# An attention and expert kernel: routing windows of 8 and 20 heads in place of 16 and 12

### Which function is being tuned?

```
x = x + conv_attention(ctx, ctx, layernorm(x))   # 32 heads of 8 channels, 16 batches, 512 positions
    # for each head: y = causal convolution of all k_i * v_j with the head's taps, plus D * k_i * v_j;
    # out_j = sum over i of y_ij * q_i
x = x + experts(layernorm(x))                    # 4096 rows of 512, 8 experts, top 2
    # router: softmax(x / |x| @ router_w), the two best, their weights normed to 1
    # out = sum over e of weight_e * (x @ Wa[e] @ Wb[e]),  Wa 512 x 128, Wb 128 x 512
```

### What was edited?

The windows hold 8 and 20 heads, so the tiles are 23 and 47. The first window opens at slot 11 (19 before); the second still opens at slot 31. From slot 11 to slot 30 a slot takes one tile, and two where its number leaves a rest of 1 by 4. The turn of the c rows on TensorE stays on up to slot 31 (`ALONE`). The steps through all experts run where a slot has no tile in the B position any more, and the second window's combinations are put between them. The first loads are reordered: taps and D come in one transfer at the head of the SyncE queue, the Toeplitz matrix of head 0 follows there, moments of the first heads are taken in smaller batches, and the weights wa and wb are loaded in alternate slots.

```
-WINDOWS = [16, 12]
+WINDOWS = [8, 20]
 def positions(s):
-    return 8 if s >= H else 6
+    return 8 if s >= H else 6 if s >= opens(NW - 1) else 4 if s % QUAD == 1 else 2
...
 def gathers():
-        while j < DENSE and len(some) < (1 if s <= H else 4) and done_slot(window_of_head(j)) < s:
+        while j < LAST and len(some) < 4 and s > H and done_slot(window_of_head(j)) < s:
...
-    return table
+    return table + [[]] * (SLOTS - len(table)) + [list(range(LAST, DENSE))]
...
 def plan_all():
-            if left and (s >= SLOTS or p % 4 == 1):
+            if left and (s >= SLOTS or p % 2 == 0 and PLAN[s][p][1] is None):
...
+def last_added(d):
+    i = d - DENSE
+    return list(range(min(DENSE, LAST + max(0, 6 * i - 4)), min(DENSE, LAST + 6 * i + 2)))
...
-ALONE = opens(0) + 1
+ALONE = opens(NW - 1) + 1
...
-def batch_count(h):
-    return 1 if h == 0 else 2 if h < 4 else 2 + h // 4
+def batch_count(h):
+    return h + 1 if h < 2 else 3 if h < 4 else 3 + h // 4
...
+            sp.dma_start(taps_mem[:, P:PAD + 1], taps).then_inc(s_taps, 16)
             load_x(0)
...
+            sp.wait_ge(s_padd, 1)
+            sp.dma_start(padded, kp).then_inc(s_padw, 16)
             load_x(1)
+            sp.wait_ge(s_padw, 16)
+            load_toeplitz(0)
...
             def weights(s):
-                n = s - 3
-                if 0 <= n < NB:
+                n, inner = divmod(s - 3, 2)
+                if 0 <= n < NB and inner == 0:
                     sp.dma_start(wa[:, :, n, :], ...)
+                elif 0 <= n < NB:
                     sp.dma_start(wb[:, part], ...)
...
-            act.dma_start(kp[:, P:PAD], taps).then_inc(s_taps, 16)
-            act.dma_start(skips[:], skip).then_inc(s_taps, 16)
-            act.wait_ge(s_padd, 1)
-            act.dma_start(padded, kp).then_inc(s_padw, 16)
             moments1(0, 0)
-            act.wait_ge(s_padw, 16)
-            act.dma_start(toep[:, 0, :], ...).then_inc(s_t[0], 16)
             norm_q(0)
             q_out(0)
-            for h in range(1, 4):
-                moments1(h, 1)
+            moments1(1, 1)
             norm_q(1)
+            for h in range(2, 4):
+                moments1(h, 2)
...
 def all_experts(s):
                     if kind == "H" and i % 2:
                         gate_hidden(d, i // 2)
+                        if i == 3:
+                            for h in last_added(d):
+                                combine(h)
```

More of the change, by code:

```diff
@@ L136, in done_slot @@
     return next(s for s in range(SLOTS) if any(kind == "B" and a == last for kind, a, b in PLAN[s]))
+LAST = FIRST[-1]
 def gathers():
     table, s, j = [], 0, 0
-    while j < DENSE:
+    while j < LAST:
         some = []
-        while j < DENSE and len(some) < (1 if s <= H else 4) and done_slot(window_of_head(j)) < s:
+        while j < LAST and len(some) < 4 and s > H and done_slot(window_of_head(j)) < s:
             some.append(j)
@@ L175 @@
 ALL = plan_all()
-END = max(SLOTS, len(GATHER) + 1, max(s for s, p in ALL) + 1)
+END = max(SLOTS, max(s for s, p in ALL)) + 1
+def last_added(d):
+    i = d - DENSE
+    return list(range(min(DENSE, LAST + max(0, 6 * i - 4)), min(DENSE, LAST + 6 * i + 2)))
 def ended_all(s):
-    return [ALL[s, p][1] for p in range(8) if (s, p) in ALL and ALL[s, p][0] == "O" and ALL[s, p][2] == 3]
+    order = []
+    for p in range(8):
+        kind, d, i = ALL.get((s, p), (None, 0, 0))
+        if kind == "H" and i == 3:
+            order += [(False, h) for h in last_added(d)]
+        elif kind == "O" and i == 3:
+            order.append((True, d))
+    return order
 EARLY = sum(len(some) for some in GATHER[:H + 1])
@@ L212, in batch_count, with build @@
 def batch_count(h):
-    return 1 if h == 0 else 2 if h < 4 else 2 + h // 4
-def build(nc, x_t, x_turned, c_t, c_flat, taps, skip, w_r, w_a, w_b, consts, out_t):
+    return h + 1 if h < 2 else 3 if h < 4 else 3 + h // 4
+def build(nc, x_t, x_turned, c_t, c_flat, taps, w_r, w_a, w_b, consts, out_t):
     padded = nc.dram_tensor("padded_taps", [H, PAD], F32, kind="Internal").ap()
@@ L240, in build @@
         wr, wr_c = sb("wr", [P, NB, E]), sb("wr_centred", [P, NB, E])
-        skips = sb("skips", [H, 1])
         x = sb("x", [P, H, L])
@@ L251, in build @@
         strips = wt[:, :, 0:W0].rearrange("p n (d c) -> p n d c", d=3)
-        kp = wt[0:H].rearrange("p n c -> p (n c)")[:, 0:PAD]
+        taps_mem = wt[0:H].rearrange("p n c -> p (n c)")
+        kp, skips = taps_mem[:, 0:PAD], taps_mem[:, PAD:PAD + 1]
         x2t = sb("x2_turned", [P, NB, CH])
@@ L421, in _ @@
             load_c(0)
+            sp.wait_ge(s_padd, 1)
+            sp.dma_start(padded, kp).then_inc(s_padw, 16)
             load_x(1)
+            sp.wait_ge(s_padw, 16)
+            load_toeplitz(0)
+            load_c_row(1)
             load_c(1)
-            load_c_row(1)
             sp.dma_start(wr[:], w_r.rearrange("(c p) e -> p c e", p=P)).then_inc(s_wr, 16)
@@ L427, in _ @@
             load_x(2)
-            load_x(3)
-            sp.wait_ge(s_padw, 16)
             load_x_turned(0)
-            for h in range(4, 8):
+            for h in range(3, 8):
                 load_x(h)
             def weights(s):
-                n = s - 3
-                if 0 <= n < NB:
+                n, inner = divmod(s - 3, 2)
+                if 0 <= n < NB and inner == 0:
                     sp.dma_start(wa[:, :, n, :], w_a[:, n * P:(n + 1) * P, :].rearrange("e p n -> p e n")).then_inc(s_wa, 16)
+                elif 0 <= n < NB:
                     part = slice(2 * n, 2 * n + 2)
@@ L453, in _ @@
                 weights(s)
-                for p, (kind, a, b) in enumerate(steps_at(s)):
+                for p in range(8):
+                    kind, a, b = steps_at(s)[p] if p < len(steps_at(s)) else (None, None, None)
                     if p == 2 and s + 2 < ALONE:
@@ L469, in _ @@
                 for w in [s - 2] if s < SLOTS else [s - 2, s - 1, s] if s == SLOTS else [s]:
[L470 to L473, removed]
+                    for through, h in ended_all(w):
+                        if through:
+                            store_all(h)
+                        else:
+                            store(h)
+                    if w <= SLOTS:
+                        for h in fetched(w - 1):
+                            store(h)
                 for win in range(NW):
@@ L480, in _ @@
                     ahead += 1
+            for h in last_added(H):
+                store(h)
             sp.wait_ge(s_out, 16 * H)
@@ L532, in _ @@
             nc.gpsimd.memset(zeros[:], 0.0).then_inc(s_set, 1)
-            pool.wait_ge(s_set, 2)
+            nc.gpsimd.memset(rstd1[:, 0:1], 1.0).then_inc(s_set, 1)
+            pool.wait_ge(s_set, 3)
+            power(shift1[:, 0:1], rstd1[:, 0:1], s_set)
+            pool.wait_ge(s_set, 4)
             scale1(0, 1, 1)
-            scale1(1, 4, 2)
+            scale1(1, 2, 2)
+            scale1(2, 4, 3)
             for s in range(END):
@@ L567, in moments1 @@
             def moments1(h, turned):
+                off = xn[:, h, :] if h < XR else junk[:]
                 act.wait_ge(s_x[h % 8], 16 * (h // 8 + 1))
-                if turned:
+                if h >= XR:
                     act.wait_ge(s_qT, turned)
@@ L574, in moments1 @@
                     act.wait_ge(s_dev1, h)
-                nc.scalar.activation(junk[:], x[:, h, :], ACT.Copy, accum_out=total1[:, h:h + 1]).then_inc(s_mo1, 1)
+                nc.scalar.activation(off, x[:, h, :], ACT.Copy, accum_out=total1[:, h:h + 1]).then_inc(s_mo1, 1)
                 act.wait_ge(s_mo1, 2 * h + 1)
@@ L578, in moments1 @@
                 act.wait_ge(s_mo1, 2 * h + 2)
-                nc.scalar.activation(junk[:], x[:, h, :], ACT.Square, bias=nmean1[:, h:h + 1], accum_out=dev1[:, h:h + 1])\
+                nc.scalar.activation(off, x[:, h, :], ACT.Square, bias=nmean1[:, h:h + 1], accum_out=dev1[:, h:h + 1])\
                     .then_inc(s_dev1, 1)
@@ L688, in evacuate @@
                         hidden_out(b)
-            act.dma_start(kp[:, P:PAD], taps).then_inc(s_taps, 16)
-            act.dma_start(skips[:], skip).then_inc(s_taps, 16)
-            act.wait_ge(s_padd, 1)
-            act.dma_start(padded, kp).then_inc(s_padw, 16)
             moments1(0, 0)
-            act.wait_ge(s_padw, 16)
-            act.dma_start(toep[:, 0, :], bass.AP(padded.tensor, 1, [[1, P], [1, L]])).then_inc(s_t[0], 16)
             norm_q(0)
             q_out(0)
-            for h in range(1, 4):
-                moments1(h, 1)
+            moments1(1, 1)
             norm_q(1)
+            for h in range(2, 4):
+                moments1(h, 2)
             for s in range(END):
@@ L1299, in _ @@
             nc.vector.memset(kp[:, 0:P], 0.0)
-            dve.wait_ge(s_taps, 32)
-            nc.vector.tensor_tensor(kp[:, P:P + 1], kp[:, P:P + 1], skips[:], ALU.add).then_inc(s_padd, 1)
+            dve.wait_ge(s_taps, 16)
```

(23 more changed lines are left out.)

### What does the profiler show before the change?

One profiled execution on the slowest core, in us unless ns is written; L12 is line 12 of the kernel. 1 busy time (PEld: TensorE's weight loads), 2 busy tenths in 40 slices (PEclk: granted clock), 3 DMA queues, 4 the chain that ended last, 5 costly groups with the idle time before them and its releaser, 6 DMA issues.

```text
span 709.8 us, 10972 instructions
## 1 busy us (share of the span) xinstructions
PE 640.9 (90%) x3260; PEld 481.7 (68%) x3260; DVE 540.5 (76%) x1078; ACT 337.6 (48%) x877; POOL 178.1 (25%) x184
## 2 busy tenths in 40 slices
PE   3988988888988898789999999999989999999994
PEld 2766766667767677567777778777767766775442
DVE  2799998999999999978888898889887433610147
ACT  4455443444534554255556566455534465564000
POOL 1000053017106303400160006000510077300660
PEclk9999999999999999899999999999999999999998
DMA  8347468226234523764465445444565389984783
GB/s 261 94 133 233 139 187 245 96 84 225 80 96 145 189 91 100 236 185 139 139 239 157 141 137 200 150 141 139 175 219 161 105 300 397 339 288 184 216 285 141
DMA packets 85736, 127.98 MB, mean 180 GB/s; under 512 B 8048, under 2 KB 40432, under 8 KB 85680
## 3 DMA queue, kind: packets, MB, share of 16 engines
q1 hardware_dynamic: 76432, 97.51, 43.2%
q0 software_dynamic: 8960, 29.37, 11.6%
q10 hardware_dynamic: 288, 0.41, 0.3%
HBM read 79.73 MB, written 47.53 MB: 179 GB/s over the span
## 4 chain that ended last, share of the span: by engine, by line
PE 60%; DVE 27%; DMA 6%; issue 5%; SPq 2%; ACT 1%; DVEq 0%; ACTq 0%
PE y L778 25%; PE h_ps L844 8%; PE o_ps L863 7%; DVE weighted L1087 4%; PE y L915 4%; PE y L888 4%; PE xg_ps L826 4%; DVE weighted L1084 4%; DVE pair L1046 2%; DVE qs L1053 2%; PE m_ps L802 2%; DVE weighted L1073 2%; DMA weighted<-in_x_turned_dram 2%; DVE weighted L1089 2%; DVE weighted L1070 2%
## 5 line engine op out<-in xcount | busy, mean ns | idle before, releaser
L778 PE MATMUL y<-pair,toep 128*128 128x320 f32 (+1 forms) x1280 | 345.0, 414 | 18.5 <-DVE weighted L1073 6.8
L778 PEld LDWEIGHTS y<-pair,toep 128*128 128x128 f32 x1280 | 234.1, 193 | 78.4 <-issue 15.8
L487 POOL TENSOR_TENSOR rstd<-ve,minus_half 128x2 f32<-128x2 f32 (+3 forms) x25 | 21.2, 848 | 369.1 <-DVE ve L1009 368.9
L844 PEld LDWEIGHTS h_ps<-wa,xg_turned 128*128 128x128 f32 x560 | 71.1, 193 | 35.3 <-issue 35.3
L1073 DVE TENSOR_TENSOR weighted<-y,qs 128x320 f32<-128x320 f32 x128 | 62.2, 486 | 27.4 <-PE y L778 25.3
L844 PE MATMUL h_ps<-wa,xg_turned 128*128 x560 | 77.1, 281 | 3.4 <-ACT hidden_turned L636 3.1
L512 POOL DMA_INDIRECT sorted_rows<-xn,slot_of x56 | 73.5, 1313 | 23.9 <-issue 14.9
L863 PE MATMUL o_ps<-wb,hidden_turned 128*128 x140 | 73.6, 608 | 0.8 <-ACT hidden_turned L636 0.8
L564 ACT COPY weighted<-weighted 128x288 f32<-128x288 f32 x64 | 28.3, 442 | 91.8 <-DVE weighted L1073 91.8
L1087 DVE TENSOR_TENSOR weighted<-weighted 128x768 f32<-128x768 f32 x64 | 61.3, 958 | 5.9 <-DMA weighted<-in_x_turned_dram 3.7
L1070 DVE TENSOR_TENSOR weighted<-y,qs 128x256 f32<-128x256 f32 x128 | 53.7, 419 | 12.2 <-PE y L778 11.4
(11 more groups left out here) (131 smaller groups left out, 876.5 us busy)
## 6 DMA issues: line engine op xcount, KB each, us to landing
xg<-sorted_rows SPq DMA_DIRECT2D x70, 256.0 KB, 3.6
outputs<-yo SPq DMA_DIRECT2D x70, 256.0 KB, 2.7
c_in<-in_c_t_dram SPq DMA_DIRECT2D x32, 352.0 KB, 4.9
x<-in_x_t_dram SPq DMA_DIRECT2D x32, 256.0 KB, 5.4
weighted<-in_x_turned_dram SPq DMA_DIRECT2D x32, 256.0 KB, 3.3
out_dram<-x SPq DMA_DIRECT2D x32, 256.0 KB, 2.9
toep<-padded_taps SPq DMA_DIRECT2D x31, 256.0 KB, 4.3
sorted_rows<-zeros SPq DMA_DIRECT2D x23, 256.0 KB, 3.9
```

What stands on the lines that cost most here:

```text
L778: product = pe.matmul(y_ps[no % YB][:, 0:hi - lo], toep[:, h % 2, (r - n) * P:(r - n + 1) * P], pair[:, h % 2, n, lo:hi], start=(n == 0), ...
L844: product = pe.matmul(h_ps[:, 0:RANK], xgt[:, n * P:(n + 1) * P], wa_flat[:, bass.ds(offsets[t] + n * RANK, RANK)], start=(n == 0), stop=( ...
```

### How fast was the old version?

| what | before |
|---|---|
| time, median of 3 | 707.82 us (707.68 to 709.51) |
| profiled execution | 711.64 us, span 709.8 us |
| TensorE (PE) busy | 640.9 us, 90% |
| VectorE (DVE) busy | 540.5 us, 76% |
| ScalarE (ACT) busy | 337.6 us, 48% |
| GpSimd (POOL) busy | 178.1 us, 25% |
| DVE busy from 120 to 160 us | 38.28 of 40 us |
| PE busy from 440 to 480 us | 40.00 of 40 us |
| first convolution starts (timeline) | 15.32 us |
| first unit weighed (timeline) | 19.27 us |
| chain of waits from 572.65 to 582.42 us | a store, register loads and a load of sorted rows; no PE work |

### Did it help?

The kernel now needs 1.0% more time.

The changed kernel takes 716.64 us (median of 4 runs, 714.36 to 717.5) against 708.66 us before: ratio 1.0102, interval 1.0074 to 1.013. It is slower, and the prediction was 700 us.

What follows compares the result with a forecast made beforehand. The prediction took VectorE to bound slots 1 to 18 and TensorE the kernel from slot 19 on. Its terms, +10, -41, +30.5, -3 and -4 us, made about -8 us: 700 us, range 690 to 710 us.

Steps and rivals of the forecast that it cites:

- The thirteen tiles: Behind the heads: thirteen more tiles at 2.35 us of TensorE each were to cost +30.5 us.
- the gain of the head slots: Slots 11 to 18 go from 15.0 to about 16.2 us (+10 us), slots 19 to 30 to 16.2 us (-41 us).
- the second term: Slots 19 to 30 were to go from 19.6 to 16.2 us each, -41 us.
- The first opening: Slot 11: its wait for the first rows, with that in slot 31, was to cost as much as the two before.
- The second opening: Slot 31: its wait for the first rows, with that in slot 11, was to cost as much as the two before.
- The first loads: At the kernel's start: starting the first convolution earlier was to give about -3 us.
- The end: Combining of heads after the last product: with combinations between the steps through all experts, about -4 us.
- The strongest way to the other side: Tile chains through ScalarE interlock with VectorE: slots take 16.9 us, twenty lose 13 us more, 713 us; chance of slower 0.17.

### Why was the prediction wrong?

**The main cause.** The change moves thirteen tiles out of the heads' slots and behind the heads, where they cost more than the slots give back for them. With the old windows put back and the rest of the change kept, the kernel took 706.75 us, ratio 0.9913; so the windows cost 1.9%, about 13 us. Behind the heads a tile costs 2.35 us of TensorE. In the kernel before, a slot without tiles took 14.8 us and a slot with three 18.9 us, so a tile there cost 1.4 us on average, and the third tile 0.7 us: with two tiles a slot still took 18.2 us. Without the third tile TensorE waits for VectorE (19.3 us in twelve waits); with it, such a wait stands on record only at the second opening (2.7 us). TensorE waits for the end of the long form, six steps on VectorE that replace the turn of the c rows on TensorE and make a head's own products; the next head's first convolution needs them.

The thirteen tiles cost +30.5 us, measured from VectorE's sum of q for head 31, the last head, to TensorE's last product (the sum of q is one instruction a head, and its distances measure the slots). Ahead of that sum the change gave back only 24.2 us, and 5.8 us of these come from the new first loads, ahead of the new tiles; so the head slots gave back 18.4 us, with some 7.5 us lost among them around the first opening, as told below. Thirteen tiles moved behind the heads in the kernel before, with windows, openings and turns as they were, made it 33 us slower (742.62 us, ratio 1.0461): the slots gave back 5.7 us, the stretch behind them grew by 33.2 us and the end by 5.8 us. The change softens this by turning the c rows on TensorE, so that a slot with few tiles gets down to 16.0 us; without that, from head 20 on, it took 750.24 us.

**The step that failed** is the gain of the head slots. The prediction set +10 us for slots 11 to 18 against a gain of 41 us behind them ("slots 19 to 30 go from 19.6 to 16.2 us (-41 us)"), -31 us together. From the sum of head 10 to that of head 18 the time went from 118.7 to 136.0 us, +17.2 us, and from head 18 to head 30 from 227.3 to 194.4 us, -32.9 us: -15.7 us together. In the second term the old slot was too long: it takes 18.9 us, not 19.6 us. The 19.6 us had been read from 400 to 520 us, which is no whole number of routing periods and has two of their long slots and part of the second opening in it. The working took TensorE as the bound there, which was recorded busy for 40.00 of 40 us, and so priced a tile at 2.35 us on both sides of head 31. That the new slot came out near the forecast 16.2 us is in part luck: the same working from 18.9 us, less three tiles, plus the turn of 1.05 us and 23 tiles in 20 slots, gives 15.6 us, and a steady slot measured 16.0 us. The Trainium skill, "Perfetto Trace Analysis" (the note ahead of its first section), calls "matmul busy time (the `TensorMatrix` row)" a bad metric for how close a kernel is to roofline, "because matmuls are pipelined". No run here shows that this misled; what the runs show is another reason: one tile less in a slot took 2 us of recorded work from TensorE and 0.7 us from the slot, since a wait took its place.

**The first opening** is the other part of that step. The prediction took the waits for the first rows to cost as much as before. The steady slots of the stretch from head 10 to head 18 are as forecast, 16.0 in place of 14.8 us, 9.7 us for eight. Of the other 7.5 us most lie at the opening: from the sum of head 10 to that of head 12 the changed kernel takes 37.8 us, and 31.3 us at the same place of a later period. TensorE waits there for the weighing, which stands behind the table of tiles that VectorE makes, and for the first rows (in brackets idle us and releaser):

```profile
165.68 1.43 PE L810 MATMUL y<-pair,toep 128*128 128x320 f32 x2 [2.86 <-DVE weighted L1102]
...
184.85 0.66 PE L858 MATMUL xg_ps<-cst,xg 128*128 128x128 f32 x4 [4.01 <-DMA xg<-sorted_rows]
```

The kernel before has such waits at its first opening too, 3.7 and 2.9 us, and from head 18 to head 20 it takes 37.1 us. But there the same place of a later period, with three tiles a slot, takes 36.6 us. The opening hardly shows among long slots and stands out among short ones. This is read from the traces; no run took the waits away.

**The second opening** leaves more waits on record after than before. Before, its stretch left one wait of over 1 us, 2.69 us for VectorE; the waits for rows were covered, since three tiles of the first window were still to do in slot 31. The chain of waits of before has a stretch of 9.8 us later on that holds only a store, register loads and a load; but a chain is not an idle engine, and TensorE's own waits on record from there to the last tile are under 3 us. After, the first window is done in slot 29, and TensorE waits twice, for the weighing and for the first rows:

```profile
497.11 1.43 PE L810 MATMUL y<-pair,toep 128*128 128x320 f32 x2 [3.81 <-DVE weighted L1102]
...
516.43 0.66 PE L858 MATMUL xg_ps<-cst,xg 128*128 128x128 f32 x4 [3.73 <-DMA xg<-sorted_rows]
```

That is 7.5 us of waits against 2.7 us, but the time does not show the difference. From the sum of head 29 to that of head 31 the opening adds 5.2 us to what the same place of a period takes elsewhere (39.9 against 34.8 us), and before it adds 4.8 us (43.8 against 38.9 us); behind head 31 the two kernels differ by thirteen tiles at 2.35 us. Opening both windows a slot later was no way to test it: it took 725.51 us, since the first rows were then waited for where no convolution was left.

**The first loads** were forecast at -3 us. The sum of head 10 comes 5.8 us earlier (156.01 to 161.80 us): 3.5 us from the start, and 2.4 us at head 8, where a wait of VectorE for a load of x, 2.4 us, is gone. That fits the loads of the expert weights, which no longer come in pairs, but was not tested alone. This part was right and too small. With the old windows put back the rest of the change is a gain, 706.75 us, ratio 0.9913.

**The end** was forecast at -4 us and came out at -1.4 us: 7.5 us behind the last product in place of 8.9 us. The new order of combinations does what it is for: with the old windows it leaves 3.2 us. But with the window of 20 heads GpSimd issues 40 indirect fetches behind the last tile, from 651.1 to 704.8 us, 1.34 us each, and the last pair lands 2.4 us after TensorE's last product.

**The strongest way to the other side** was named as 713 us by an interlock of ScalarE and VectorE in slots of 16.9 us. The time came out on that side, but not in that way: the slots took 16.0 us.

What stays open is the exact split of the 13 us that the windows cost between tiles, openings and end. Against the profiled kernel with the old windows put back, the changed one loses 17.3 us from head 10 to head 18, wins 35.8 us from there to head 31, and loses 26.4 us from there to the last product and 4.3 us behind it; 1.9 us are won ahead of head 10, and +10.3 us of span remain. No run took the openings' waits away alone. VectorE was not full in the slots with the long form (78.0 of 90 us busy with three tiles): that its late handing over sets their length is read from TensorE's waits, and was not tested by moving the step.

### What carries over to other kernels?

Before work is moved out of a stage, measure what that stage loses when only that work is taken from it: an engine recorded busy for all of a stretch may still carry its last piece nearly for free, because without it the engine would wait for another. A repeated instruction with one place in each stage is a better ruler for that than busy shares. And where a pipeline opens a new phase, keep some work of the old one beside it: opened where nothing was left beside it, the second window held TensorE for 6.46 us, with a low clock behind.

### What did the runs show of the hardware?

A wait of 3 to 4 us of TensorE cost more than its length, since the granted clock fell with it, from its level of 2.4 GHz to that of 1.2 GHz. The windows of the changed kernel around the second opening (stretch, us, busy us of PE, PEld, DVE, ACT, POOL, granted clock, DMA share, GB/s) show both dips:

```profile
492.00:500.00 8.00, 4.19 (x16) 3.15 (x15) 7.38 (x23) 1.58 (x4) 3.89 (x5) 0.79 0.56 200
500.00:508.00 8.00, 7.47 (x40) 5.66 (x39) 7.86 (x11) 3.63 (x10) 0.00 (x0) 1.00 0.68 206
508.00:516.00 8.00, 4.70 (x20) 3.37 (x18) 5.17 (x14) 0.63 (x2) 0.91 (x2) 1.00 0.56 161
516.00:524.00 8.00, 7.57 (x35) 6.09 (x36) 4.38 (x10) 3.56 (x8) 0.70 (x1) 0.79 0.37 120
```

A clock of 0.79 over 8 us is 1.7 us of TensorE's full speed lost, (1 - 0.79) x 8, beside the waits of 3.81 and 3.73 us themselves. The second dip lies behind its wait, when TensorE is already busy again for 7.57 of 8 us. The Trainium skill, "TensorE: Matmul & The Clock Gate" (Part 1, on the clock gate), says that the clock falls to 1.2 GHz when the engine has been idle; the trace agrees, with 0.79 beside 3.8 us of idle. The clock fell behind a shorter wait too: from 280 to 284 us the longest wait of TensorE on record is 1.35 us, for ScalarE, and from 284 to 288 us its clock is 0.62 though it is busy throughout.

```profile
280.00:284.00 4.00, 2.65 (x17) 1.83 (x16) 3.76 (x12) 1.76 (x5) 1.54 (x2) 1.00 0.76 250
284.00:288.00 4.00, 4.00 (x20) 3.44 (x19) 2.58 (x8) 1.68 (x4) 0.70 (x1) 0.62 0.20 61
```

The slot around it, from the sum of head 17 to that of head 18, takes 19.9 us, and 18.2 us at the same place of the next period.

The second surprise is how much a late step of VectorE costs: the long form adds about 1.8 us of work to VectorE (0.41 + 0.29 + 0.22 + 0.20 + 0.69 + 0.69 us in place of 0.68 us), but a one-tile slot with it takes 3.5 us more than one without, and TensorE's recorded wait for its last step is 3.3 us a slot (39.8 us in 12 waits). That its late place in VectorE's order does this was not tried by moving it.
